# Transfers by a timetable, stacked rows issued one by one, and adjacency tiles on ScalarE's queue

**Trace summary.** One profiled execution on the slowest core, in us unless ns is written; L12 is line 12 of the kernel. 1 busy time (PEld: TensorE's weight loads), 2 busy tenths in 40 slices (PEclk: granted clock), 3 DMA queues, 4 the chain that ended last, 5 costly groups with the idle time before them and its releaser, 6 DMA issues.

```text
span 2956.9 us, 60277 instructions
## 1 busy us (share of the span) xinstructions
PE 2790.8 (94%) x23360; PEld 2252.9 (76%) x23360; DVE 2151.5 (73%) x4165; ACT 1969.1 (67%) x3537; POOL 745.3 (25%) x1078
## 2 busy tenths in 40 slices
PE   4799999999999999998999989999899999999998
PEld 3678777877878778787787878878778777878776
DVE  2477877777777777786777768778677777777775
ACT  2467876766766667676676667667677666767664
POOL 4221323122231222312223122332223222231100
PEclk7899999999999999999999999999999999999999
DMA  7485665676566756658458576486664876656562
GB/s 253 137 218 164 172 172 154 188 212 174 158 175 186 214 158 178 191 163 239 144 164 213 169 213 173 144 228 172 204 172 144 218 204 181 169 157 172 168 184 73
DMA packets 280474, 530.32 MB, mean 179 GB/s; under 512 B 21632, under 2 KB 119936, under 8 KB 278144
## 3 DMA queue, kind: packets, MB, share of 16 engines
q1 hardware_dynamic: 280192, 526.47, 62.9%
HBM read 404.75 MB, written 121.63 MB: 178 GB/s over the span
## 4 chain that ended last, share of the span: by engine, by line
PE 77%; DMA 12%; DVE 6%; SPq 2%; issue 2%; POOL 1%; ACT 1%; POOLq 0%; DVEq 0%
PE ps L604 25%; PE ps L619 14%; PE ps L594 13%; PE ps L648 11%; PE ps L657 6%; PE ps L681 5%; DMA o_in<-o_split 5%; DMA adj_sb<-in_adj 5%; DVE prob L793 3%; DVE probT L803 2%; PE ps L664 1%; SPq L317 1%; DMA x_ln<-in_x 1%; PE ps L629 1%; DMA q_split<-qf 1%
## 5 line engine op out<-in xcount | busy, mean ns | idle before, releaser
L793 DVE CUSTOM_DVE_ANT_0 prob<-ps,adj_sb 128x1024 f32<-128x1024 f32 x1024 | 1249.2, 1222 | 404.3 <-PE ps L594 343.0
L724 ACT ACTIVATE prob<-prob,neg_max 128x1024 f32<-128x1024 f32 x1024 | 1180.6, 1153 | 233.7 <-DVE neg_max L793 228.8
L604 PE MATMUL ps<-ident,prob 128*128 128x128 f32 x8192 | 1100.1, 277 | 50.3 <-DVE probT L803 44.6
L604 PEld LDWEIGHTS ps<-ident,prob 128*128 128x128 f32 x8192 | 961.8, 142 | 226.5 <-DVE probT L803 60.3
L803 DVE COPY probT<-ps 128x512 f32<-128x512 f32 x1024 | 703.6, 687 | 307.5 <-PE ps L619 182.0
L733 ACT COPY probT<-ps 128x512 f32<-128x512 f32 x1024 | 598.7, 585 | 468.3 <-PE ps L604 375.7
L594 PE MATMUL ps<-k_stack,q_stack 128*128 128x512 f32 x2048 | 672.7, 410 | 17.6 <-DMA q_stack<-q_split 17.1
L619 PE MATMUL ps<-probT,v_sb 128*32 128x256 f32 x8192 | 468.6, 381 | 0.0
L648 PE MATMUL ps<-hT_hi,w_proj 128*128 128x512 f32 x1024 | 449.7, 443 | 2.5 <-ACT raw L750 1.6
L594 PEld LDWEIGHTS ps<-k_stack,q_stack 128*128 128x128 f32 x2048 | 362.0, 193 | 73.6 <-issue 17.1
L619 PEld LDWEIGHTS ps<-probT,v_sb 128*32 128x32 f32 x8192 | 253.1, 110 | 200.2 <-issue 46.4
(11 more groups left out here) (70 smaller groups left out, 1827.3 us busy)
## 6 DMA issues: line engine op xcount, KB each, us to landing
adj_sb<-in_adj SPq DMA_DIRECT2D x256, 512.0 KB, 5.6
k_stack<-k_split SPq DMA_DIRECT2D x128, 512.0 KB, 10.8
q_stack<-q_split SPq DMA_DIRECT2D x256, 256.0 KB, 6.8
x_ln<-in_x SPq DMA_DIRECT2D x132, 256.0 KB, 4.1
w_proj<-w_split SPq DMA_DIRECT2D x64, 512.0 KB, 5.6
k_split<-kf SPq DMA_DIRECT2D x64, 512.0 KB, 3.6
q_split<-qf SPq DMA_DIRECT2D x64, 512.0 KB, 6.6
o_split<-o_hl SPq DMA_DIRECT2D x120, 256.0 KB, 5.9
```

The lines of the kernel that those rows point to most:

```text
L604: mm = pe.transpose(ps[:, 4 + half, c * P:(c + 1) * P], prob[:, u % DEEP, (4 * half + c) * P:(4 * half + c + 1) * P], ident[:])
L724: act.activation(prob[:, u % DEEP, :], prob[:, u % DEEP, :], ACT.Exp, bias=neg_max[:, n % 2, u % PAIR:u % PAIR + 1], scale=-1.0, accum_out ...
L793: dve.tensor_tensor_reduce(prob[:, u % DEEP, :], ps[:, 2 * (u % 2):2 * (u % 2) + 2, :].rearrange("p h m -> p (h m)"), adj_sb[:, tile % 2, ...
```

**Timings so far.**

| quantity | before |
|---|---|
| median of 3 runs | 2948.39 us (2946.57 to 2948.81) |
| the profiled execution: its own time, its span | 2958.7 us, 2956.9 us |
| TensorE busy | 2790.8 us (94%) |
| VectorE, ScalarE busy | 2151.5 us (73%), 1969.1 us (67%) |
| hardware queue q1: 16 engines' share | 62.9% |
| all DMA | 530.32 MB, mean 179 GB/s |
| adjacency tile, 512 KB, median issue to landing | 5.6 us, 256 issues |
| k stack row, 512 KB | 10.8 us, 128 issues |
| q stack row, 256 KB | 6.8 us, 256 issues |

**Computes.**

```python
h = jnp.maximum(_layernorm(x, axis=-1), 0.0)
q, k, v = (split_heads(h @ W.T) for W in (Wq, Wk, Wv))     # 16 heads of 32
bias = (adj + adj)[:, None]
a = jnp.einsum('bhnd,bhmd->bhnm', q, k) * D ** (-0.5) + bias
row_nonzero = jnp.any(a != 0, axis=-1, keepdims=True)
a = jnp.where(row_nonzero, a, -jnp.inf)
p = jax.nn.softmax(a, axis=-1)
p = jnp.where(jnp.isnan(p), 0.0, p)
o = jnp.einsum('bhnm,bhmd->bhnd', p, v).transpose(0, 2, 1, 3).reshape(B, N, D)
return x + o @ Wo.T
```

**Patch.** Rows of a k or q stack are issued one at a time, each in a slot of its own table. Adjacency tiles from the third on are issued by ScalarE, on its own queue, behind a slot's copy. Stores of split k and q stand three slots behind the end of their piece, the next weights, x and y two, of the last batch's y one. The loads for an output piece are parted: the heads four slots ahead, on a wait for the output piece that last read the buffer, the residual one slot ahead, on the store of y. Most pieces lie four slots earlier.

```diff
--- before.py
+++ after.py
@@ -40,7 +40,6 @@
 PAIR = 2 * HPG
 NP = U // PAIR
 LEAF = 128
-OUT_AHEAD = 3
 DEEP = 4
 ADJ_AHEAD = 2
 RAWS = 2
@@ -83,20 +82,20 @@
 def schedule():
 
     kqz = (4, 4, 4, 1, 4, 1)
-    pieces = pieces_of(0, V, run(0, 2, 2, 2, 2)) + pieces_of(1, KQZ, run(8, 3, 3, 3, 1, 3, 1))
+    pieces = pieces_of(0, V, run(0, 2, 2, 2, 2)) + pieces_of(1, KQZ, run(8, 2, 3, 3, 1, 2, 1))
     for b in range(B):
         at = b * U
-        pieces += pieces_of(b * G + 2, KQZ, run(at + 24, *kqz)) + pieces_of(b * VH + 1, V, run(at + 42, 3, 3, 3, 3))
-        pieces += pieces_of(b * G + 3, KQZ, run(at + 54, *kqz))
+        pieces += pieces_of(b * G + 2, KQZ, run(at + 20, *kqz)) + pieces_of(b * VH + 1, V, run(at + 38, 3, 3, 3, 3))
+        pieces += pieces_of(b * G + 3, KQZ, run(at + 50, *kqz))
         if b + 1 < B:
-            pieces += pieces_of(b + 1, LN, [(at + 72 + 4 * t,) for t in range(NT)])
-            pieces += pieces_of((b + 1) * G, KQZ, run(at + 104, *kqz)) + pieces_of((b + 1) * VH, V, run(at + 122, 3, 3, 3, 3))
-            pieces += pieces_of((b + 1) * G + 1, KQZ, run(at + 134, *kqz))
+            pieces += pieces_of(b + 1, LN, [(at + 68 + 4 * t,) for t in range(NT)])
+            pieces += pieces_of((b + 1) * G, KQZ, run(at + 100, *kqz)) + pieces_of((b + 1) * VH, V, run(at + 118, 3, 3, 3, 3))
+            pieces += pieces_of((b + 1) * G + 1, KQZ, run(at + 130, *kqz))
         else:
             pieces += pieces_of(b, OUT, run(at + 110, 3, 3) + run(at + 118, 3, 3) + run(at + 126, 2) + run(at + 130, 1) +
                                 run(at + 133, 1, 1))
         if b:
-            pieces += pieces_of(b - 1, OUT, [range(at + 73 + 4 * t, at + 76 + 4 * t) for t in range(NT)])
+            pieces += pieces_of(b - 1, OUT, [range(at + 69 + 4 * t, at + 72 + 4 * t) for t in range(NT)])
     pieces.sort()
     assert all(p[0][-1] < q[0][0] for p, q in zip(pieces, pieces[1:]))
     return [((), kind, 0, i) for kind, i in LN + KQZ] + pieces
@@ -104,10 +103,12 @@
 
 PIECES = schedule()
 NUMBER = {piece[1:]: n for n, piece in enumerate(PIECES)}
-STACK_K, STACK_Q = (18, 2, 2, 18), (21, 18, 18, 22)
+K_ROWS_AT = ((18, 18, 18, 22), (6, 10, 14, 18), (6, 10, 14, 18), (14, 18, 18, 22))
+Q_ROWS_AT = ((22, 22, 26, 26), (18, 18, 22, 22), (18, 18, 22, 22), (22, 22, 26, 26))
+Q_SECOND_AT = (UPG - 2, UPG - 2, UPG + 2, UPG + 2)
 SPLIT = ("k", "q", "ln")
 ROWS4 = P // HD
-STATS, STATS_STEP = 35, 4
+STATS, STATS_STEP = 31, 4
 STATS_END = STATS + STATS_STEP * NT
 DIRECT = PRODUCTS_ALL - NP // 2
 END_LOADS = UNITS - UPG + 10
@@ -300,23 +301,20 @@
                 else:
                     sp.dma_start(q_split[:, :, cols], qf[:].bitcast(F32)).then_inc(s_qdr, 16)
 
-            def stack_k(g):
+            def stack_k(g, r):
 
                 sp.wait_ge(s_kdr, 16 * 2 * (g + 1))
-                for r in range(ROWS4):
-                    sp.dma_start(k_stack[r * HD:(r + 1) * HD, g % 2].bitcast(F32),
-                                 k_split[:, r % 2, :].rearrange("(h d) n -> d h n", d=HD)).then_inc(s_kst, 16)
-
-            def stack_q(g, half):
+                sp.dma_start(k_stack[r * HD:(r + 1) * HD, g % 2].bitcast(F32),
+                             k_split[:, r % 2, :].rearrange("(h d) n -> d h n", d=HD)).then_inc(s_kst, 16)
+
+            def stack_q(g, half, r):
 
                 cols = slice(half * HALF, (half + 1) * HALF)
                 if g:
                     sp.wait_ge(s_qk, (g - 1) * UPG + (half + 1) * UPG // 2)
                 sp.wait_ge(s_qdr, 16 * (2 * g + half + 1))
-                for r in range(ROWS4):
-                    sp.dma_start(q_stack[r * HD:(r + 1) * HD, :, cols].bitcast(F32),
-                                 q_split[:, r // 2, cols].rearrange("(h d) n -> d h n", d=HD)
-                                 ).then_inc(s_qst[half], 16)
+                sp.dma_start(q_stack[r * HD:(r + 1) * HD, :, cols].bitcast(F32),
+                             q_split[:, r // 2, cols].rearrange("(h d) n -> d h n", d=HD)).then_inc(s_qst[half], 16)
 
             def load_x(b, t):
                 sp.dma_start(x_ln[:, t % 2, :], x[b, t * P:(t + 1) * P, :]).then_inc(s_x[t % 2], 16)
@@ -327,15 +325,8 @@
                 sp.wait_ge(s_bn, b * NT + t + 1)
                 load_x(b, (t + 2) % NT)
 
-            def load_adj(tile):
-
-                if tile >= 2:
-                    sp.wait_ge(s_max, HPG * (tile - 1))
-                    b, t = divmod(tile - 2, NT * G)
-                    if t < NT:
-                        sp.wait_ge(s_tree1, b * NT + t + 1)
-                b, t = tile // (NT * G), tile % NT
-                sp.dma_start(adj_sb[:, t % 2, :], adj[b, t * P:(t + 1) * P, :]).then_inc(s_adj[t % 2], 16)
+            def load_first_adj(t):
+                sp.dma_start(adj_sb[:, t, :], adj[0, t * P:(t + 1) * P, :]).then_inc(s_adj[t], 16)
 
             def store_heads(n):
 
@@ -345,18 +336,21 @@
                 sp.dma_start(o_split[n // NP % 2, :, n // 4 % G, :, cols].rearrange("s p n -> p s n"),
                              o_hl[:].bitcast(F32)).then_inc(s_ost, 16)
 
-            def load_out_inputs(b, t):
+            def load_heads(b, t):
 
                 rows = slice(t * P, (t + 1) * P)
-
-                if b or t >= 2:
-                    sp.wait_ge(s_y[t % 2], 16 * ((b * NT + t) // 2))
-                sp.dma_start(x_res[:, t % 2, :], x[b, rows, :]).then_inc(s_xr[t % 2], 16)
-
+                if (b, t) >= (0, 2):
+                    sp.wait_ge(s_piece, NUMBER["out", b - (t < 2), (t - 2) % NT] + 1)
                 sp.wait_ge(s_ost, 16 * (b * NP + (G - 1) * 4 + t // 2 + 1))
                 for part in (HI, LO):
                     sp.dma_start(o_in[:, t % 2, part].bitcast(F32), o_split[b % 2, part, :, :, rows].rearrange("g p n -> p g n")
                                  ).then_inc(s_oin[t % 2], 16)
+
+            def load_residual(b, t):
+
+                if b or t >= 2:
+                    sp.wait_ge(s_y[t % 2], 16 * ((b * NT + t) // 2))
+                sp.dma_start(x_res[:, t % 2, :], x[b, t * P:(t + 1) * P, :]).then_inc(s_xr[t % 2], 16)
 
             def load_end():
 
@@ -376,26 +370,33 @@
                     sp.wait_ge(s_y[t % 2], 16 * ((B - 1) * (NT // 2) + t // 2 - 1))
                 sp.dma_start(x_end[t % 4], x[B - 1, t * P:(t + 1) * P, :]).then_inc(s_xend[t % 4], 16)
 
-            def after_piece(n, kind, g, i):
-
-                if kind == "ln" and i + 2 < NT:
-                    sp.wait_ge(s_piece, n + 1)
-                    load_x(g, i + 2)
-                if kind in ("k", "q"):
-                    if g:
-                        sp.wait_ge(s_kst if kind == "k" else s_qst[i], 16 * ROWS4 * g)
-                    sp.wait_ge(s_lo, splits_before(n + 1))
-                    store_half(kind, i)
+            def store_split(n, kind, g, i):
+
+                if g:
+                    sp.wait_ge(s_kst if kind == "k" else s_qst[i], 16 * ROWS4 * g)
+                sp.wait_ge(s_lo, splits_before(n + 1))
+                store_half(kind, i)
+
+            def next_weights(n, kind, g, i):
+
                 if kind in QK_WEIGHTS and i == 1 and g + 1 < B * G:
                     sp.wait_ge(s_piece, n + 1)
                     load_weights(QK_WEIGHTS.index(kind), g + 1)
                 if kind == "v" and i == NT // TPV - 1 and g + 1 < B * VH:
                     sp.wait_ge(s_piece, n + 1)
                     load_v_weights(g + 1)
-                if kind == "out":
-                    sp.wait_ge(s_evac, n + 1)
-                    done = x_res[:, i % 2, :] if g + 1 < B else x_end[i % 4]
-                    sp.dma_start(y[g, i * P:(i + 1) * P, :], done).then_inc(s_y[i % 2], 16)
+
+            def next_x(n, kind, b, t):
+
+                if kind == "ln" and t + 2 < NT:
+                    sp.wait_ge(s_piece, n + 1)
+                    load_x(b, t + 2)
+
+            def store_y(n, b, t):
+
+                sp.wait_ge(s_evac, n + 1)
+                done = x_res[:, t % 2, :] if b + 1 < B else x_end[t % 4]
+                sp.dma_start(y[b, t * P:(t + 1) * P, :], done).then_inc(s_y[t % 2], 16)
 
...
-            for u in range(UNITS + TAIL):
+            for u in range(UNITS + TAIL + 1):
                 g, s = divmod(u, UPG)
                 b, ub = divmod(u, U)
+                for n, kind, x_of, i in finished_at(u - 3):
+                    if kind in QK_WEIGHTS:
+                        store_split(n, kind, x_of, i)
+                for r in range(ROWS4):
+                    if g + 1 < B * G and s == K_ROWS_AT[g % G][r]:
+                        stack_k(g + 1, r)
+                    if g + 1 < B * G and s == Q_ROWS_AT[g % G][r]:
+                        stack_q(g + 1, 0, r)
+                    over, rest = divmod(u - Q_SECOND_AT[r], UPG)
+                    if rest == 0 and 0 <= over < B * G - 1:
+                        stack_q(over + 1, 1, r)
                 for n, kind, x_of, i in finished_at(u - 1):
-                    after_piece(n, kind, x_of, i)
```

(55 more changed lines are left out.)

**Outcome.** The edit saved 3.8% of the run time.

The changed kernel takes 2837.69 us (median of 4 runs, 2835.36 to 2839.32) against 2948.21 us (4 runs): a ratio of 0.9619, 95% interval 0.9606 to 0.9632, 110.5 us less. The profiled executions differ by more, 2837.5 against 2956.9 us of span, since the one of before was some 10 us above its median.

What follows compares the result with a forecast made beforehand. TensorE was taken to bound the kernel, with only idle and slow-clock time to win. Savings of 5.8 us idle and 5.5 us clock, 11.3 a batch, 79 in seven, gave 2948 - 79 = 2869 us, range 2840 to 2908.

Steps and rivals of the forecast that it cites:

- the output pieces' inputs arrive late and no longer would: Where output pieces run, late o_in waits nearly vanish: TensorE idle falls from 7.97 to 2.2 us, saving 5.8 a batch.
- the neighbour's 2% of idle: TensorE's idle share in the 230 us stretch between transfers' stalls, taken as what the output stretch would reach.
- the clock of the output stretch would rise from 0.94: In the 110 us where output pieces run, the mean clock reaches 0.99, saving 5.5 us a batch.
- the adjacency waits lie mostly in the same stretches, so I add nothing for them: VectorE's adjacency waits were placed mostly where the output pieces run, so no separate gain was summed for them.
- lead hides much of VectorE's 50.8 us of adjacency waits: VectorE's 20 adjacency waits, 50.8 us in all, were said to be much hidden by two units of lead.
- The rival, ScalarE's 254 issues of adjacency tiles on the path: ScalarE's issues, 0.376 us each, 95 us in all, delay TensorE: near 2964 us; chance of slower 0.05.

**Why the prediction was wrong.**

The prediction was 2869 us, range 2840 to 2908, faster; measured were 2837.69 us. The direction held, and so did the mechanism where the output pieces run; the size fell just outside the range, as one kind of stall elsewhere was put at nothing: 79 us of gain were summed, 110.5 came.

The main cause of the measured gain: TensorE no longer waits for transfers that come late, and so its clock no longer falls. From 130 us to 57 us before the end it idles for 24.3 us instead of 97.5 (73.2 us), and is busy for 2625.7 us instead of 2672.5 with the same matmuls (46.8 us), as the mean granted clock goes from 0.98 to 1.00. The idle time won is 49.0 us of waits on `o_in`, the heads that come back for the output pieces, and 24.2 us of waits behind VectorE's copies, most of which had been held up by late adjacency tiles.

- That the output pieces' inputs arrive late and no longer would: right. TensorE's 49.0 us of waits on o_in are gone. The sum had 5.8 us a batch, 40.6 in all, for the idle time of that stretch, because it left it the neighbour's 2% of idle.
- That the clock of the output stretch would rise from 0.94: right, to 1.00. The sum had 38.5 us for it; the whole clock term, stalls elsewhere included, measured 46.8 us.
- That "the adjacency waits lie mostly in the same stretches, so I add nothing for them": this is the step that failed. In seven batches, about 130 us ahead of the output pieces, an adjacency tile was issued behind 3 MB of stack rows and landed after 16.25 to 17.18 us, where the median was 5.6. These seven places hold 35.8 of VectorE's 50.8 us of adjacency waits. Behind each TensorE waited 3.63 to 4.33 us for VectorE's copy, 27.2 us in all, and then ran at the lower clock: 10 us around one of them had a mean clock of 0.83 with 1.00 on both sides. That one stall was 4.33 of the 4.67 us of idle time in the neighbouring stretch, the 230 us ahead of the output pieces, that served as the standard of undisturbed work. From 130 us to 57 us before the end TensorE's waits behind VectorE's copies fell from 43.1 to 18.9 us, 24.2 us for which the sum had nothing. By the profiled executions the sum was 40.9 us short (120.0 against 79.1): these 24.2 us, 8.4 us of waits on o_in and 8.3 us of clock. The medians leave 31.5 us, as the profiled execution of before was some 10 us above its median.
- That lead hides much of VectorE's 50.8 us of adjacency waits: in part. Of 5.55 us at one late tile TensorE saw 4.33.
- The rival, ScalarE's 254 issues of adjacency tiles on the path, near 2964 us: it did not come about. Moving the adjacency to ScalarE does have a price, by another way and a smaller one. With adjacency issued by SyncE and all else as changed, the kernel took 2825.89 us, some 10 us less by the ratios to the kernel before; for the tile looked at, ScalarE asks 7.8 us ahead of its use and SyncE 12.2 us.

Which part of the change did it? No single one is needed. From the changed kernel, undoing the single rows, the lead of o_in, the late stores or the earlier pieces, one at a time, left it between 2829 and 2847 us; putting adjacency back on SyncE made it 2826. Put alone into the kernel before, single rows gave 2941.97 us (their gain went into 43.7 us of new waits on the q stack), earlier pieces 2946.31 (they end the late adjacency tiles, but waits on o_in rise from 49.0 to 79.1 us), adjacency on ScalarE 2935.14. Single rows and earlier pieces together gave 2885.40 us, 63 us less: with the rows alone TensorE waited for the q stack, with the pieces alone for o_in behind the burst, and together the new waits on the q stack are gone and those on o_in are 31.7 us. The rest of the gain comes with the other parts. Which of them (the lead of o_in, late stores) or which pair brings it was not tried and stays open; the own queue is not needed for it.

**What to carry to other kernels.**

A transfer came late here when much was issued just ahead of it and it was asked for shortly before its use. In the changed kernel either guard (the spaced rows, the lead of o_in) could be taken away, with ratios of 0.9654 and 0.9633 instead of 0.9619, while single parts put into the kernel before gained at most half a per cent: parts of such a change can look worthless one by one, in both directions. Before taking a "quiet" stretch as the standard, look for a stall in it. And count a stall of some 4 us twice: the wait, and the slow clock behind it. Before moving a load to another engine's queue, look at when that engine's program can ask for it.

**What was unexpected of the hardware.**

After a wait of 4.33 us TensorE ran at its lower level for a while: eight transposes took 1.81 us instead of 1.04, and the 10 us around it had a mean granted clock of 0.83, with 1.00 in the 110 us on either side. In the changed kernel, where the longest wait behind VectorE's copy was 2.0 us, the mean granted clock from 130 us to 57 us before the end was 1.00. An adjacency tile on a queue of its own was hardly better protected in the kernel before: VectorE waited 44.8 us instead of 50.8, and a tile asked for just behind a 2 MB k stack landed after 11.65 us, although the median landing fell from 5.6 to 4.4 us.
